# Routing logits of a mixture of experts: fp32 matmuls of eight columns, or fp16 halves with all four products

## The diff under test

The transposed `y` is kept as two fp16 halves: ScalarE copies the high half out of PSUM, VectorE subtracts it there and writes the low half. The router's weights are split once, at set-up, into halves scaled by `WS` = 64. The logits are then 16 fp16 matmuls, all four products of the halves for each of the four chunks. They come out 64 times larger, so the maximum is taken raw and then scaled by -1/64 in a second instruction, and the exponential scales its input.

```diff
+        wr_h = sb("wr_h", [P, CH, 2, 8], F16)
...
-        yt = sb("yt", [P, E])
+        yt = sb("yt", [P, 2, E], F16)
+        top_raw = sb("top_raw", [P, 1])
...
+            dve.wait_ge(in_b.sem, 16 * len(loads_b))
+            dve.tensor_scalar(wr_h[:, :, 0, :], wr[:], WS, None, ALU.mult).then_inc(pre.sem, 1)
+            dve.wait_ge(pre.sem, 6)
+            dve.scalar_tensor_tensor(wr_h[:, :, 1, :], wr[:], WS, wr_h[:, :, 0, :], ALU.mult, ALU.subtract).then_inc(pre.sem, 1)
...
-            eng.wait_ge(pre.sem, 5)
+            eng.wait_ge(pre.sem, 7)
...
         def route(pe, t):
             g, b = t
-            wait(pe, y_copied, g, b + 1)
-            for c in range(CH):
-                last = pe.matmul(bank[5][:, 0:8], yt[:, c * P:c * P + P], wr[:, c, :], start=(c == 0), stop=(c == CH - 1))
+            wait(pe, yt_lo, g, b + 1)
+            for i, (c, (a, w)) in enumerate(itertools.product(range(CH), (*PASSES, (1, 1)))):
+                last = pe.matmul(bank[5][:, 0:8], yt[:, a, c * P:c * P + P], wr_h[:, c, w, :], start=(i == 0), stop=(i == 4 * CH - 1))
             last.then_inc(route_mm.sem, 1)
...
                 wait(act, y_tr, C[0], C[1] + 1)
-                act.activation(yt[:], bank[6][:], ACT.Copy).then_inc(y_copied.sem, 1)
+                act.activation(yt[:, 0, :], bank[6][:], ACT.Copy).then_inc(y_copied.sem, 1)
...
-                act.activation(ex, bank[5][:, 0:8], ACT.Exp, bias=neg_max, accum_out=total).then_inc(exp_done.sem, 1)
+                act.activation(ex, bank[5][:, 0:8], ACT.Exp, bias=neg_max, scale=1.0 / WS, accum_out=total).then_inc(exp_done.sem, 1)
...
+            if C:
+                link(y_copied, C)
+                dve.tensor_tensor(yt[:, 1, :], bank[6][:], yt[:, 0, :], ALU.subtract).then_inc(yt_lo.sem, 1)
             if heavy:
                 k_lo_half(1)
...
                 link(route_mm, C)
-                dve.tensor_reduce(neg_max, bank[5][:, 0:8], AX_X, ALU.max, negate=True).then_inc(max_done.sem, 1)
+                dve.tensor_reduce(top_raw[:], bank[5][:, 0:8], AX_X, ALU.max).then_inc(raw_done.sem, 1)
+                link(raw_done, C)
+                dve.tensor_scalar(neg_max, top_raw[:], -1.0 / WS, None, ALU.mult).then_inc(max_done.sem, 1)
```

More of the change, by code:

```diff
@@ L1 @@
+import itertools
 from contextlib import ExitStack
@@ L1239, in attention_phase @@
         nrm_add, nrm_inv, o_done, x1_done, x1_lo, h_hi, h_lo = (sem(k, G) for k in ("nrm_add", "nrm_inv", "o_done", "x1_done", "x1_lo", "h_hi", "h_lo"))
+        yt_lo, raw_done = sem("yt_lo", G), sem("raw_done", G)
         s_done, st_done, mv_done, var_done, y_c, y_done, aw_lo = (sem(k, G) for k in ("s_done", "st_done", "mv_done", "var_done", "y_c", "y_done", "aw_lo"))
```

## What the kernel has to compute

```python
x = x + attention(condition(x), W_qkv, RF, W_out, b_out)
xf = adapter_layernorm(x, language, ...)            # 4096 tokens x 512
scores = softmax(xf @ router_w, axis=-1)            # router_w: 512 x 8, fp32
expert_weights, top_experts = top_k(scores, 2)
for k in range(2):                                  # eight experts, capacity 512
    out = out + dispatch(xf, top_experts[:, k], w1, w2) * expert_weights[:, k]
x = x + out + bias
```

## Baseline

| what | value |
|---|---|
| time, median of three | 3018.48 us (3016.56 to 3021.41) |
| the profiled execution: its time / its span | 3020.32 us / 3018.5 us |
| TensorE (PE) busy, of the span | 2872.6 us, 95% |
| VectorE (DVE) busy | 1881.7 us, 62% |
| ScalarE (ACT) busy | 1189.4 us, 39% |
| GpSimd (POOL) busy | 811.6 us, 27% |
| 1100 to 1200 us, in the attention phase: PE / DVE busy | 100.00 / 58.65 us |

### Its profile

The page is one execution under the profiler, slowest core; times in us unless marked ns, Lnnn a source line. Parts: engine busy times, 40 slices in busy tenths (PEclk is TensorE's granted clock), DMA queues, the critical chain, the costliest instruction groups (busy, mean ns, idle before and its releaser), DMA issues. The chain is left out here.

```text
span 3018.5 us, 50557 instructions
## 1 busy us (share of the span) xinstructions
PE 2872.6 (95%) x19924; PEld 1690.2 (56%) x19924; DVE 1881.7 (62%) x4159; ACT 1189.4 (39%) x2323; POOL 811.6 (27%) x887
## 2 busy tenths in 40 slices
PE   6999999996999999999999499999999999999998
PEld 3454555543545545545555366666666666666665
DVE  6566666664556556546547576767676666666663
ACT  6443344442423223223223344445454444444441
POOL 2444444432125234234234210111111101111100
PEclk9999999998999999999999699999999999999999
DMA  4000110002323223223222322323232223222211
GB/s 169 29 27 30 43 43 29 15 27 86 132 71 120 66 68 120 67 67 120 70 67 97 109 91 64 93 68 97 70 98 64 78 63 83 65 77 75 80 43 15
DMA packets 72443, 218.45 MB, mean 72 GB/s; under 512 B 14048, under 2 KB 14896, under 8 KB 67472
## 3 DMA queue, kind: packets, MB, share of 16 engines
q1 hardware_dynamic: 36240, 124.62, 11.7%
q0 software_dynamic: 26752, 73.83, 10.2%
q10 hardware_dynamic: 9216, 16.78, 1.4%
HBM read 175.30 MB, written 42.34 MB: 72 GB/s over the span
## 5 line engine op out<-in xcount | busy, mean ns | idle before, releaser
L2043 PE MATMUL e_bank<-e_w,e_hh 128*128 128x512 f16 x3072 | 725.5, 379 | 1.7 <-DVE e_ys L2143 1.3
L1999 PE MATMUL e_bank<-e_xs,e_w 128*128 128x256 f16 x5376 | 653.8, 274 | 15.1 <-DVE e_pre L2172 9.7
L1999 PEld LDWEIGHTS e_bank<-e_xs,e_w 128*128 128x128 f16 x5376 | 526.7, 98 | 149.7 <-DVE e_pre L2172 10.2
L2043 PEld LDWEIGHTS e_bank<-e_w,e_hh 128*128 128x128 f16 x3072 | 299.9, 98 | 285.0 <-DVE e_ys L2143 3.3
L2209 POOL DMA_INDIRECT out_dram<-e_ys,e_give x64 | 101.5, 1587 | 632.1 <-DVE e_ys L2143 618.1
L86 PE MATMUL a_bank<-a_ct,a_wq 128*128 128x512 f16 x768 | 185.9, 408 | 22.4 <-DMA a_ct<-cond_t 21.9
L2131 DVE CAST e_hh<-e_hf 128x512 f16<-128x512 f32 x256 | 108.8, 425 | 152.2 <-ACT e_hf L2101 89.3
L887 POOL TENSOR_TENSOR c_acc<-c_acc,c_lagged 128x448 f32<-128x448 f32 (+6 forms) x224 | 170.8, 762 | 120.5 <-DVE c_lagged L783 105.3
L2133 DVE TENSOR_TENSOR e_hh<-e_hf,e_hh 128x512 f16<-128x512 f32 x256 | 177.3, 693 | 8.8
L86 PE MATMUL a_bank<-a_wk,a_ct 128*128 128x512 f16 x768 | 176.0, 379 | 0.0
L86 PE MATMUL a_bank<-a_wv,a_ct 128*128 128x512 f16 x768 | 175.9, 379 | 0.0
(11 more groups left out here) (277 smaller groups left out, 4931.4 us busy)
## 6 DMA issues: line engine op xcount, KB each, us to landing
e_stage<-in_experts_dram SPq DMA_DIRECT2D x128, 512.0 KB, 4.3
c_xt_in<-in_x_t_dram SPq DMA_DIRECT2D x8, 1024.0 KB, 7.7
c_x_in<-in_x_dram SPq DMA_DIRECT2D x8, 1024.0 KB, 5.0
cond_t<-c_prod_h SPq DMA_DIRECT2D x8, 1024.0 KB, 3.8
a_ct<-cond_t SPq DMA_DIRECT2D x32, 256.0 KB, 4.2
a_xr<-in_x_dram SPq DMA_DIRECT2D x32, 256.0 KB, 3.8
out_dram<-a_xo ACTq DMA_DIRECT2D x32, 256.0 KB, 2.0
tokens<-a_y ACTq DMA_DIRECT2D x32, 256.0 KB, 2.0
```

Source lines behind the costliest of these rows:

```text
L1999: last = pe.matmul(out, w1[:, j, a, c, w, :], xs[:, k, b, c, x, :], start=(start and n == 0), stop=(n == 5), skip_group_check=not start)
L2043: last = pe.matmul(bank[4 + q][:], hh[:, f % 4, a, q * P:q * P + P], w2[:, f, w, :], start=(f == 0 and i == 0), stop=(f == FC - 1 and i == 2))
```

## A guess before measuring

TensorE was taken to set the pace in the attention phase. 22 of 32 blocks save 0.42 us, 9.2 us, less 1.4 us at group starts and 0.3 us set-up: 7.5 us, giving 3011 us, range 3006 to 3017.

## Measured

About level: a run takes 0.41% less time than it did.

The changed kernel takes 3006.75 us (median of five runs, 3006.3 to 3012.88), beside 3021.41 us (3016.56 to 3022.59) for the kernel before: ratio 0.9959, 95% interval 0.9945 to 0.9974, so by the ratio about 12.4 us less (8 to 17); the medians lie 14.7 us apart. The 3021.41 us is the median of five runs, the three of the first table and two more.

A forecast was written before the change was run, and what follows sets the result against it.

The forecast's parts named there:

- The main cause: In attention blocks, TensorE would spend 0.45 us on the logits instead of 0.87, saving about 0.42 us a block.
- The pitch of the small matmuls: In the logits on TensorE, each of the 16 fp16 matmuls was estimated at 28 ns, 0.45 us a block.
- The rival: Logits matmuls at 57 ns, 0.91 us, save nothing; VectorE adds 0.2 us in 32 blocks: 3025 us; slower, chance 0.08.
- VectorE's added work: In each block, about 0.69 us for y's low half fits idle time; 0.2 us for the maximum hides in later slack.
- The later stretch of VectorE's slot: Behind the attention division, up to the low half of v, VectorE would gain 0.2 us instead of 0.42.
- the group starts: At seven group starts, 0.42 us turns into wait, plus about 0.2 us of the block before: 1.4 us off.
- The drain: In three blocks at the end of the attention pipeline, the gain and VectorE's added link would cancel.
- the set-up: Set-up for the change would cost 0.3 us once.

## Looking back

### Why the prediction came out on the right side, and where it was off

**The main cause is the predicted one.** In the attention phase TensorE runs back to back, and the routing matmuls (those of the logits) hold it 0.40 us a block instead of 0.87. The step from one block's routing to the next falls from 21.50 to 21.04 us, in every ordinary slot alike. With one of the four fp16 products kept and the other three left out, the step is 20.74 us; with VectorE's part of the change alone and the fp32 matmuls kept, it stays 21.50 us and the time is that of before (ratio 0.9999, 0.9990 to 1.0009). The prediction was 7.5 us less, 3011 us in a range of 3006 to 3017; measured were 3006.75 us, a ratio of 0.9959 (0.9945 to 0.9974), some 12.4 us less. That is inside the range by 0.75 us only. In the profiled executions 14.0 us went: 10.0 us in 22 steps, 4.2 us at the starts of groups, which the prediction had as a loss of 1.4 us, and 0.2 us the other way in the rest.

**The pitch of the small matmuls**, the time from one start to the next, was estimated at 28 ns, between 17.5 and 57 ns that neighbours showed; it is 0.40 / 16 = 25 ns. So a block gains 0.46 us, not 0.42: 21 ordinary steps and the first step of the drain (the last three steps, in which no new block enters) gave 10.0 us, where the sum had 9.2 us for 22 blocks. The rival, 57 ns and no gain, took the pitch of matmuls with 128 columns for that of matmuls with eight. The Trainium skill (TensorE: Matmul & The Clock Gate, section "Wait — 56ns, not 53.3ns?") says that matmuls never start closer than about 25 ns, however few their columns. The trace agrees for the routing, at 25 ns, but not for the 48 attention matmuls with half-size weights in the same slot, which went at 0.84 / 48 = 17.5 ns on average.

**VectorE's added work** was said to hide in its idle time, and did: 0.68 us for the low half went into the idle time ahead of the low half of k, which shrank from 1.67 to 1.07 us. The later stretch of VectorE's slot, up to the low half of v, moved up by 0.31 us, not the 0.2 forecast.

**The step that failed: the group starts.** Seven times, at the first slot of a group, TensorE waits for the last load of conditioned input and then runs the 96 query matmuls of the group. The prediction had the gain lost there, turned into a longer wait, and 0.2 us of the block before it as well: 1.4 us taken off the sum. The waits did grow, by 3.8 us in all, 0.54 each (0.47 of the routing and 0.07 of the block before). But the seven steps across a start got shorter by 4.2 us, because the query matmuls behind the waits took 4.7 us less. The granted clock sets their length: 20.72 us at 1.00, where earlier loads had removed the wait, and 23.4 us at 0.88 behind the waits of the kernel before. In those seven blocks the time at a granted clock of 0.50 (1.2 GHz) was 38.3 us before and 28.7 us after; half of the difference, 4.8 us, accounts for the 4.7. The prediction priced a wait by its length and left out the slow stretch that begins in it and runs on behind it. A spare load of 128 KB in the kernel before made the waits 4.9 us longer, and the blocks behind them 4.0 us shorter; so a longer wait need not cost its length. With the waits removed, the change gives an even 0.46 us at the starts too, so none of the uneven gain comes from the matmuls themselves. The Trainium skill (same page, section "HAM oscillation — how this bites in real kernels") says that a wait for DMA throttles TensorE, so that the next tile starts slow. The traces agree, with 0.88 behind a wait and 1.00 without.

**What stays open** is why the slow stretch was shorter in four of the seven waits after the change (their blocks took 22.1 to 22.4 us, with 2.9 to 3.4 us at 0.50; the other three and all seven of before had 4.8 to 5.8 us of it). With one product of four, five of seven blocks were short like that; with the fp32 logits and the loads unchanged, none of fourteen in two traces; with the fp32 logits and a spare load, one of seven in each of two traces. So a longer wait goes along with it but does not decide it: the fp32 waits of up to 4.0 us had the long stretch, and one wait of 2.9 us after the change the short one. In the other six blocks with the 128 KB load the gain came in another way: there the clock fell earlier before the block, and the wait took in more of the slow stretch. The 4.2 us at the starts are thus measured in one trace, and shown to come from the clock, but not explained to the end; that they helped is luck as far as the prediction goes.

**The drain and the set-up** were small, as forecast, but the drain did not cancel: its first step gave 0.37 us, and its two last cost 1.27 us, 1.1 us of which VectorE's part alone shows. The stretch after the last routing fell by 0.78 us. The two set-up instructions took 0.37 us. The trace reached its first routing 2.5 us sooner, of which about 1.9 us were there by 45 us, behind a stretch of untouched code with a clock of 1.00 instead of 0.77, and the experts' phase gave 2.2 us back.

### What to carry to other kernels

Where an engine runs back to back, price a change by its start-to-start time in the slot and count the slots in which something else sets the pace; here 22 steps of nearly 0.46 us gave the bulk. Small fp32 matmuls can be worth replacing by several fp16 ones: here four fp32 matmuls of eight columns took 0.87 us, sixteen fp16 ones 0.40 us. A wait of TensorE is to be priced with the slow clock behind it: removing seven waits of 3.1 us here gave 36.7 us, more than the change itself.

### What the runs showed that was not expected

- Waits made longer by 4.9 us in all, by a spare load of 128 KB per group, cost the kernel nothing that could be measured (ratio 1.0005, 0.9996 to 1.0015), and the 672 query matmuls behind them ran 4.0 us shorter; with 256 KB the waits were 9.0 us longer and the steps lost 4.3 us.
- Code ahead of and behind the attention phase, identical but for two set-up instructions, differed by 2.5 and 2.2 us between two traces, in opposite directions: as much as some of the terms of the sum.
